# State-space scan in a decoder kernel: the rows of C by a transfer through memory, 1/A in the adding matrices, the logarithm on ScalarE

## The edit

The C rows of a batch (16 by 256) are written from SBUF to memory, and read back once per chunk: four of them, 1024 columns, to each of the 128 partitions (512 KB), into four buffers in turn. VectorE's product with C reads that buffer and no longer PSUM. The four spreading matmuls per chunk are gone, and the matrices of the adding matmuls are ident times 1/A of the state (still f32, 128x128), where ident itself stood. ln(1 + u) is one ScalarE activation, where there were four squares on ScalarE and five VectorE instructions. The second split of C (C_parts, one ScalarE and one VectorE instruction per batch) is gone, and some PSUM banks are given out anew, so that a few waits fall away.

```diff
-        SEL = sb("SEL", [64, 16, P], F32R)
+        SEL = sb("SEL", [P, 16, P])
+        def C_columns(t):
+            return big[:, 4096 + 1024 * (t % 4):5120 + 1024 * (t % 4)]
+        c_rows = nc.dram_tensor("c_rows", (B, 16, S), F32, kind="Internal").ap()
...
+            def scan_rows(b):
+                sp.wait_ge(sem("L2a_bc"), 2 * b + 2)
+                sp.dma_start(c_rows[b], C_rows(b)).then_inc(sem("L2a_C_rows"), 16)
+
+            def scan_columns(t):
+                b, c = t // 4, t % 4
+                if c == 0:
+                    sp.wait_ge(sem("L2a_C_rows"), 16 * (b + 1))
+                if t >= 2:
+                    sp.wait_ge(C_landed(t), 16 * (t // 2))
+                if t >= 4:
+                    sp.wait_ge(sem("L2a_hc"), t - 3)
+                sp.dma_start(C_columns(t).rearrange("p (k c) -> p k c", k=4),
+                             c_rows[b, 4 * c:4 * c + 4, :].unsqueeze(0).broadcast_to([P, 4, S])).then_inc(C_landed(t), 16)
...
+                if s == "L1f":
+                    scan_rows(0)
+                    scan_columns(0)
+                    scan_columns(1)
+                    sp.wait_ge(sem("y"), before("L2a", "y"))
+                    scan_columns(2)
+                    scan_columns(3)
+                if s == "L2a":
+                    scan_rows(1)
+                    for t in range(4, 4 * B):
+                        scan_columns(t)
+                        if t % 4 == 2 and t // 4 + 1 < B:
+                            scan_rows(t // 4 + 1)
...
-                    for k in range(4):
-                        mm = nc.tensor.matmul(PS[:, CB + k // 2, (k % 2) * S:(k % 2 + 1) * S], SEL[:, 4 * c + k, :], C_parts(b),
-                                              start=True, stop=True)
-                    mm.then_inc(sem(f"{n}_C"), 1)
...
-                        mm = nc.tensor.matmul(PS[:, YB, 0:S], ident, chunk("h", t)[:, k * S:(k + 1) * S],
+                        mm = nc.tensor.matmul(PS[:, YB, 0:S], SEL[:, 4 * c + k, :], chunk("h", t)[:, k * S:(k + 1) * S],
                                               start=False, stop=c == 3 and k == 3)
...
-                for k in range(first, first + 2):
-                    nc.scalar.activation(squares[:, k, :], u_of(b), ACT.Square, bias=log_shift[:, k:k + 1], scale=LOG_SCALE)\
-                      .then_inc(sem("L2a_q"), 1)
+            def scan_logarithm(b):
+                act.wait_ge(sem("L2a_u"), 2 * b + 2)
+                nc.scalar.activation(u_of(b), u_of(b), ACT.Ln, bias=onesf[:, 0:1]).then_inc(sem("L2a_log"), 1)
...
-                        ins = nc.vector.scalar_tensor_tensor(series, squares[:, i - 1, :], LOG_PARTS[i - 1][1], series,
-                                                             ALU.add, ALU.mult)
...
-                line.step(nc.vector.scalar_tensor_tensor(z_of(b), z_of(b), 0.0, series, ALU.max, ALU.subtract))
+                line.step(nc.vector.scalar_tensor_tensor(z_of(b), z_of(b), 0.0, u_of(b), ALU.max, ALU.add))
...
-                    dve.wait_ge(sem(f"{n}_C"), t + 1)
-                    nc.vector.tensor_tensor(h, h, flat(PS[:, 4:6, :]), ALU.mult).then_inc(sem(f"{n}_hc"), 1)
+                    dve.wait_ge(C_landed(t), 16 * (t // 2 + 1))
+                    nc.vector.tensor_tensor(h, h, C_columns(t), ALU.mult).then_inc(sem(f"{n}_hc"), 1)
```

More of the change, by code:

```diff
@@ L144, in weight_columns @@
     add("L2a", "L2a_last", 1)
-    add("L2a", "L2a_highs", 1)
-    add("L2a", "L2a_lows", 1)
-    add("L2a", "L2a_state", 16)
     add("L2a", "L2a_D", 1)
@@ L221 @@
 W_X_AT, W_V_AT, W_Y_AT, W_LAST = -5, -4, 4, 5
-SCAN_X, SCAN_PROJECT, SCAN_STEP_SIZE, SCAN_U, SCAN_RATIO, SCAN_SERIES, SCAN_DT = -9, -8, -7, -6, -5, -4, -3
+SCAN_X, SCAN_PROJECT, SCAN_STEP_SIZE, SCAN_U, SCAN_DT = -9, -8, -7, -6, -3
 SCAN_START, SCAN_CROSS, SCAN_Y, SCAN_OUT, SCAN_STATS, SCAN_DONE = -2, 2, 4, 6, 7, 8
@@ L230 @@
 STAGES = ORDER
-LOG_ROOT, LOG_SCALE = 2.4194707425046156, 0.48723226089924426
-LOG_PARTS = ((-0.9918850628266984, 0.2904928761906005), (-0.5069436691520021, 0.7378365641687619),
-             (0.07727219974878878, 0.686452519544989), (0.5119895265136734, 0.20871187744273326))
 TURNED = [s for s in ORDER if s in ATTNS and ATTNS[s].turned_scores]
@@ L529, in step_size, with C_rows, C_landed @@
             return KT[:, 4 + b % 2, :]
-        def C_parts(b):
-            return KS[0:64, 0, b % 4, :]
+        def C_rows(b):
+            return OT[32:48, b % 4, :]
+        def C_columns(t):
+            return big[:, 4096 + 1024 * (t % 4):5120 + 1024 * (t % 4)]
+        def C_landed(t):
+            return sem(f"L2a_C{t % 2}")
         def CB_rows(b):
@@ L541, in z_of @@
             return OT[:, 6 + b % 2, :]
-        low_rank, series = OT[64:128, 4, :], xs[:, :, :].rearrange("p j c -> p (j c)")
+        low_rank = OT[64:128, 4, :]
         crossed, summed_x = (XB[:, k, :, :].rearrange("p j d -> p (j d)") for k in range(2))
@@ L553, in first_decay @@
             return KT[:, 7, 232:248]
-        def result_bank(b):
-            return 4 if b == B - 1 else 7
         def u_of(b):
             return (OT[:, 5, :], KT[:, 6, :])[b % 2]
-        diag, most, log_shift = KT[:, 7, 0:P], KT[:, 7, P:P + 1], KT[:, 7, P + 1:P + 5]
-        squares = masks[:, :].rearrange("p (k c) -> p k c", k=4)
-        inverse_rest, inverse_parts = On[0:64, 0, 0:P], On[0:64, 0, P:2 * P]
+        diag, most = KT[:, 7, 0:P], KT[:, 7, P:P + 1]
+        inverse_A = On[:, 0, 0:16]
         def slot_x(e):
@@ L1851, in scan_turn_x @@
                     pe.wait_ge(sem("L2a_u"), 2 * b - 1)
[L1852 to L1855, removed]
                 if b < B:
@@ L1965, in L2a @@
                 n = "L2a"
[L1966 to L1975, removed]
-                    for k in range(4):
-                        mm = nc.tensor.matmul(PS[:, CB + k // 2, (k % 2) * S:(k % 2 + 1) * S], SEL[:, 4 * c + k, :], C_parts(b),
-                                              start=True, stop=True)
-                    mm.then_inc(sem(f"{n}_C"), 1)
+                RESULT_BANK, CROSS_BANK, YB = 4, 5, 6
                 def summed(t):
@@ L1988, in summed @@
                     for k in range(4):
-                        mm = nc.tensor.matmul(PS[:, YB, 0:S], ident, chunk("h", t)[:, k * S:(k + 1) * S],
+                        mm = nc.tensor.matmul(PS[:, YB, 0:S], SEL[:, 4 * c + k, :], chunk("h", t)[:, k * S:(k + 1) * S],
                                               start=False, stop=c == 3 and k == 3)
                     mm.then_inc(sem(f"{n}_summed"), 1)
[L1993 to L1996, removed]
                 def cross(b):
-                    bank_free(b)
-                    nc.tensor.matmul(PS[:, 7, 0:S], w_rows(f"{n}_AT", 32, 48), CB_rows(b), start=True, stop=True)\
+                    pe.wait_ge(sem(f"{n}_rows"), 2 * b + 1)
+                    if b:
+                        pe.wait_ge(sem(f"{n}_y_read"), 2 * b - 1)
+                    nc.tensor.matmul(PS[:, CROSS_BANK, 0:S - 1], w_rows(f"{n}_AT", 32, 48), CB_rows(b)[:, 0:S - 1], start=True, stop=True)\
                       .then_inc(sem(f"{n}_turned_out"), 1)
@@ L2004, in result @@
                     pe.wait_ge(sem(f"{n}_y_read"), 2 * b + 2)
-                    if b < B - 1:
-                        bank_free(b + 1)
+                    if b:
+                        pe.wait_ge(sem(f"{n}_out"), b)
                     for j in range(2):
-                        mm = nc.tensor.transpose(PS[:, result_bank(b), S + j * P:S + (j + 1) * P], summed_x[:, j * P:(j + 1) * P], ident)
+                        mm = nc.tensor.transpose(PS[:, RESULT_BANK, j * P:(j + 1) * P], summed_x[:, j * P:(j + 1) * P], ident)
                     mm.then_inc(sem(f"{n}_turned_out"), 1)
                 scan_turn_x(2)
-                spread_c(0)
+                pe.wait_ge(sem("var"), before(n, "var"))
                 for _ in range(10):
@@ L2016, in L2a @@
                 for t in range(4 * B + 1):
-                    if 0 < t < 4 * B:
-                        spread_c(t)
                     if t:
@@ L2548, in scan_projected @@
                 if b >= 4:
[L2549 to L2552, removed]
+                    act.wait_ge(sem("L2a_C_rows"), 16 * (b - 3))
+                nc.scalar.activation(C_rows(b), PS[0:16, 7, 0:S], ACT.Identity, bias=w_rows("L2a_bfront", 0, 16))
                 nc.scalar.activation(low_rank, PS[64:128, 7, 0:S], ACT.Identity, bias=w_rows("L2a_bfront", 64, 128))\
@@ L2558, in scan_small_exponential @@
                 if b >= 2:
-                    act.wait_ge(sem("L2a_series"), b - 1)
                     act.wait_ge(sem("L2a_dt"), b - 1)
@@ L2564, in scan_small_exponential @@
                 nc.scalar.activation(u_of(b), u_of(b), ACT.Exp, scale=-1.0).then_inc(sem("L2a_u"), 1)
-            def scan_squares(b, first):
+            def scan_logarithm(b):
                 act.wait_ge(sem("L2a_u"), 2 * b + 2)
-                if b:
-                    act.wait_ge(sem("L2a_series"), b)
```

(51 more changed lines are left out.)

## What the kernel has to compute

```python
proj = x @ W_in + b_in                    # the 16 B and the 16 C of each position
dt = clip(softplus((x @ W_dt1 + b_dt1) @ W_dt2 + b_dt2), 1e-7, 1e6)   # (B, S, 128)
decay[b, s, d, n] = exp(dt[b, s, d] * A[d, n])
state[s] = decay[s] * state[s - 1] + (decay[s] - 1) / A[d, n] * B[b, s, n] * x[b, s, d]
y[b, s, d] = sum_n(state[b, s, d, n] * C[b, s, n]) + D[d] * x[b, s, d]
x = layernorm(x + y)
```

## The kernel as it stood

| | |
|---|---|
| median of 3 runs | 1720.66 us (1709.7 to 1728.14) |
| profiled execution | 1728.67 us, span 1726.8 us |
| TensorE matmul / weight load | 1509.5 us (87%) / 1083.3 us (63%) |
| VectorE | 1231.5 us (71%) |
| ScalarE | 997.9 us (58%) |
| GpSimd | 594.2 us (34%) |
| chain that ended last, by engine | PE 49%, DVE 13%, POOL 13%, issue 12%, ACT 11%, DMA 1% |
| first to last scan instruction (L3524) | 775.2 to 955.0 us |
| product with C (L3528) | 32 instructions of 1.22 us |
| weights loaded during 640 to 1020 us | transfers of 2449.5, 1538.0 and 300.0 KB: 9.3, 6.4 and 2.9 us to landing |

### Its profile

The page is one execution under the profiler, slowest core; times in us unless marked ns, Lnnn a source line. Parts: engine busy times, 40 slices in busy tenths (PEclk is TensorE's granted clock), DMA queues, the critical chain, the costliest instruction groups (busy, mean ns, idle before and its releaser), DMA issues.

```text
span 1726.8 us, 34149 instructions
## 1 busy us (share of the span) xinstructions
PE 1509.5 (87%) x12661; PEld 1083.3 (63%) x12661; DVE 1231.5 (71%) x2790; ACT 997.9 (58%) x2035; POOL 594.2 (34%) x800
## 2 busy tenths in 40 slices
PE   6588878789998898789999899998889999989975
PEld 5344436678787555567788667665549984755542
DVE  1688864697776798447888577758844448659888
ACT  4499943367666577356766255547754443157765
POOL 2455535578887021342222223220001111511223
PEclk9799979899999999989999999999988999799985
DMA  3200121200000000000000100000000000000000
GB/s 134 112 14 13 38 93 37 63 10 2 1 1 1 2 2 2 8 14 25 1 1 1 59 2 2 2 13 2 2 2 1 1 10 1 1 19 2 2 1 25
DMA packets 14788, 31.08 MB, mean 18 GB/s; under 512 B 1537, under 2 KB 10017, under 8 KB 13857
## 3 DMA queue, kind: packets, MB, share of 16 engines
q1 hardware_dynamic: 13602, 26.81, 4.5%
q0 software_dynamic: 1024, 2.10, 0.4%
HBM read 22.60 MB, written 6.29 MB: 17 GB/s over the span
## 4 chain that ended last, share of the span: by engine, by line
PE 49%; DVE 13%; POOL 13%; issue 12%; ACT 11%; DMA 1%; SPq 0%; POOLq 0%; DVEq 0%; ACTq 0%
PE PS L1488 5%; PE PS L1541 4%; POOL big L866 4%; ACT big L2361 4%; PE PS L1813 3%; DVE negmax L2938 3%; PE PS L1802 3%; POOL big L854 3%; PE PS L1891 3%; ACT big L2339 2%; PE PS L1989 2%; PE PS L1563 2%; POOL big L862 2%; PE PS L1391 2%; PE PS L1467 2%
## 5 line engine op out<-in xcount | busy, mean ns | idle before, releaser
L2339 ACT ACTIVATE big<-PS 128x1024 f32<-128x1024 f32 (+1 forms) x256 | 249.3, 974 | 157.4 <-PE PS L1495 156.9
L2938 DVE TENSOR_REDUCE negmax<-PS 128x4 f32<-128x1024 f32 x192 | 234.8, 1223 | 57.6 <-PE PS L1488 52.9
L1488 PE MATMUL PS<-KS,QS 32*128 32x256 f32 (+1 forms) x1152 | 133.4, 316 | 33.5 <-DVE negmax L2938 21.0
L1488 PEld LDWEIGHTS PS<-KS,QS 32*128 32x128 f32 x1152 | 87.3, 186 | 106.7 <-ACT big L2339 76.1
L740 POOL TENSOR_TENSOR rstd<-veps,mhalf 128x2 f32<-128x2 f32 x72 | 51.4, 714 | 249.5 <-DVE veps L2812 240.0
L1495 PE MATMUL PS<-QS,KS 32*128 32x256 f32 (+1 forms) x1152 | 133.8, 319 | 1.4 <-ACT big L2339 1.4
L1541 PE MATMUL PS<-big,V 128*32 128x256 f32 (+1 forms) x2048 | 133.6, 379 | 0.3 <-DVE V L3030 0.3
L766 POOL TENSOR_TENSOR res<-resb,XB 128x256 f32<-128x256 f32 x24 | 17.4, 727 | 254.7 <-ACT resb L2425 254.7
L2957 DVE SCALAR_TENSOR_TENSOR QT<-PS,wint 128x1024 f32<-128x1024 f32 x64 | 77.3, 1220 | 17.7 <-PE PS L1433 17.0
L808 POOL TENSOR_SCALAR KT<-QT 128x1024 f32<-128x1024 f32 x64 | 66.6, 1040 | 66.5 <-DVE QT L2957 63.3
L1495 PEld LDWEIGHTS PS<-QS,KS 32*128 32x128 f32 x1152 | 84.7, 187 | 5.5 <-issue 3.7
(11 more groups left out here) (498 smaller groups left out, 4086.4 us busy)
## 6 DMA issues: line engine op xcount, KB each, us to landing
W<-in_wpack SPq DMA_DIRECT2D x1, 4180.0 KB, 14.0
W<-in_wpack SPq DMA_DIRECT2D x1, 2560.0 KB, 8.7
W<-in_wpack SPq DMA_DIRECT2D x1, 2449.5 KB, 9.3
y_rows<-one_more SPq DMA_DIRECT2D x1, 2048.0 KB, 9.4
masks<-in_mask SPq DMA_DIRECT2D x8, 256.0 KB, 2.9
x_rows<-x_tok SPq DMA_DIRECT2D x16, 128.0 KB, 2.0
W<-in_wpack SPq DMA_DIRECT2D x1, 1538.0 KB, 6.4
x_tok<-in_x SPq DMA_DIRECT2D x1, 1024.0 KB, 4.8
```

Of the source, the lines that this page charges most:

```text
L1488: mm = nc.tensor.matmul(PS[:, MAXB[half], o], QS[r, bm % 2, tm, j * P:(j + 1) * P], KS[r, bm % 2, tm, k], start=not a.causal, stop=last)
L2339: nc.scalar.activation(PX[:, T % 2, 2 * p:2 * p + 2, 0:cols], PS[:, exp_banks(g)[0]:exp_banks(g)[0] + 2, 0:cols], ACT.Exp, scale=a.scale). ...
L2938: ins = nc.vector.tensor_reduce(negmax[:, h:h + 2, :].rearrange("p h j -> p (h j)"), banks.rearrange("p h (j k) -> p (h j) k", j=2), AX.X, ...
```

## A guess before measuring

TensorE was taken to set the pace of the scan, with VectorE limiting once per batch. Gains of 21 + 4 = 25 us, less 2 for waits that move elsewhere, gave 1698 us, range 1686 to 1713 us.

## On the chip

Change in run time: -1.4%.

The changed kernel takes 1698.02 us (median of 5 runs, 1689.23 to 1702.66), the kernel before 1716.77 us over its 5 runs (1709.7 to 1728.14). These two medians lie 18.8 us apart. The ratio over all runs is 0.9861 with a 95% interval of 0.9819 to 0.9904: 1.4% faster, about 24 us (16 to 31). In what follows, a gain in us for a whole launch is worked out from such a ratio.

What follows compares the result with a forecast made beforehand.

Steps and rivals of the forecast that it cites:

- the total: Whole launch: 1698 us predicted, range 1686 to 1713 us, with chance 0.64 for faster by over 1%.
- 32 x 0.67 = 21 us, all on the chain: Scan stage, TensorE: removing four spreading matmuls in each of 32 chunks, 0.67 us per chunk, saves 21 us.
- I count 4 us: Scan stage, VectorE: some 2.9 us less work per batch gives back part of TensorE's 1.1 us idling, 4 us.
- the table loads: ScalarE, if Exp and Ln don't share a table: two loads per batch, 16 x 1.28 = 20 us.
- the transfers of C cost nothing: Scan stage: 512 KB per chunk, asked for up to four chunks ahead, should land in 3 to 5 us; nothing counted.
- the adding matmuls cost the same with 1/A in their weights: Scan stage, TensorE: the matmuls adding the states, 1.9 us per chunk, only change their weights and cost the same.

## Review

### Why the prediction was right in total, and wrong in its parts

The main cause of the gain is that two engines, TensorE and VectorE, were relieved in one change: the 128 matmuls that spread C went off TensorE and the five-instruction logarithm went off VectorE. Over whole launches each part paid by itself. The C part alone (C by transfer, 1/A in the adding matrices, the old logarithm kept) brought about 14 us (ratio 0.9919, 0.9888 to 0.9951), the logarithm alone about 11 us (0.9935, 0.9903 to 0.9966), and both together about 24 us (0.9861, 0.9819 to 0.9904): within these intervals the two simply add up, though the intervals are wide enough to hide a gap of several us.

In a steady batch, one batch in the middle of the scan at full clock, they don't. It took 23.32 us before, 23.06 us with the C part alone, 22.40 us with the logarithm alone and 20.86 us with both, which is 0.26, 0.92 and 2.46 us less. Two things are behind that gap. Each engine was close to the length of a batch (TensorE busy 22.2 of 23.3 us, VectorE 20.1), so the one held the batch when the other was relieved. And with the C part alone VectorE lost 1.49 us per batch to GpSimd's products, for 0.34 us before; in a batch in which one of the two delays was missing the same kernel took 22.36 us. How much of the gap is the one and how much the other isn't separated.

- **Right: the total.** It forecast 1698 us, a gain of 23; measured were 1698.02 us, ratio 0.9861 (0.9819 to 0.9904). The exact hit is luck: two of its terms were off in opposite directions, 21 us for C where 14 were measured and 4 us for the logarithm where 11 were, and single runs of the changed kernel lie between 1689 and 1703 us.
- **Wrong: "32 x 0.67 = 21 us, all on the chain".** This step priced the four spreading matmuls per chunk at their whole time, because they stood on the chain of waits in the kernel before. It failed: taken away alone they brought about 14 us over the launch (8 to 19), 9.0 us in the touched stages, from the first SiLU to the last scan instruction (237.8 for 246.8 us, with 41.0 us at TensorE's lower clock level for 30.7), and 0.26 us in a steady batch; put back as useless work into the changed kernel, they cost 9.1 us in the touched stages (229.2 for 220.1 us), 5 us by the ratios, and 1.19 us in a steady batch. VectorE was busy 20.1 of 23.3 us and, at the step where the series, the softplus and the normalisation meet between two scans, it became the limit as soon as TensorE was not: in the kernel with the C part alone no TensorE work was left on the chain of a steady batch.
- **Wrong: "I count 4 us" for the shorter VectorE work.** The logarithm alone, paying for its own table loads, brought about 11 us over the launch (6 to 17). In the touched stages it was 14.6 us (232.2 for 246.8 us), of which an estimated 6 are the clock, at its lower level for 17.1 us instead of 30.7. The term was sized as the 1.1 us of TensorE's idling per batch, of which it took a part; a steady batch gave 0.92 us, eight of them about 7. It was also taken as the small extra to the matmuls' gain, while in a steady batch most of the matmuls' gain came only with it.
- **Half right: the table loads.** They were named as the way to lose 20 us and left out of the sum. They came, 15 of them at 1.28 us. With the matmuls still there, TensorE was busy 22.2 of 22.4 us and none of the loads was on the chain, so they cost at most 0.2 us a batch; in the changed kernel they are on the chain, and an activation that needs no other table in the logarithm's place made a batch 0.83 us shorter (20.03 for 20.86) and the touched stages 6.6 us, up to 3 of them by the clock. The 2.56 us of loads per batch thus cost a third of themselves: with them gone, TensorE, busy 19.0 of 20.0 us, holds most of the batch. They are one thing that the predicted sum lacked on the minus side. The other is VectorE's instruction that GpSimd holds up, on the chain of the changed kernel with 0.85 us per batch, of which 0.34 us were there before.
- **Right: the transfers of C cost nothing.** 32 of 512 KB landed in 3.3 to 5.1 us, median 3.7, within the 3 to 5 forecast, and no wait of VectorE is put down to them. What the queue waited for was free buffers (126.9 us in all for VectorE's products).
- **Right: the adding matmuls cost the same with 1/A in their weights:** eight of them take 1.89 us in one piece of the changed kernel's timeline and 1.99 us before, at a full clock in both.

### What to carry to other kernels

The chain of waits prices work only until the next engine takes over: before its rows are summed, put the busy time of every engine in one steady period beside the period, and cap the gain by the distance to the second engine and by where that engine's work bunches up. When two engines are both near the period, a steady batch can make either change look nearly worthless alone (0.26 and 0.92 us here, 2.46 us together) while whole launches show both (14 and 11 us of 24): look at both measures before dropping one. A single trace has its own share of the lower clock (13.7 to 41.0 us of the same stages here), so put the granted clock beside every stretch that is compared. A table switch on ScalarE costs what ScalarE's slack doesn't cover, so look at the slack after the change, not before it (at most 0.2 us of a batch here beside a busy TensorE, and 0.83 us when TensorE had been relieved).

### What was not expected of the hardware

VectorE's instructions with two SBUF inputs were held up while GpSimd ran a product of SBUF operands. In the changed kernel the first softplus instruction (L3416) takes 1.28 us where its twin takes 0.43, and it ends at 854.69 us, which is within 0.15 us of the end of GpSimd's product (853.37 + 1.04 = 854.41 us, begun just before it) plus 0.43 us for its own work. The timelines of VectorE and of GpSimd:

```profile
853.41 1.28 DVE L3416 SCALAR_TENSOR_TENSOR OT<-OT,KT 128x256 f32<-128x256 f32 x1
854.72 0.43 DVE L3417 SCALAR_TENSOR_TENSOR KT<-OT,KT 128x256 f32<-128x256 f32 x1
```
```profile
840.79 0.71 POOL L932 TENSOR_TENSOR KT<-KT 128x16 f32<-128x16 f32 x1 [0.89 <-issue]
841.58 0.22 POOL L934 TENSOR_TENSOR KT<-KT 128x16 f32<-128x16 f32 x1
...
853.37 1.04 POOL L911 TENSOR_TENSOR QT<-x_tok,rt 128x512 f32<-128x512 f32 x1 [4.01 <-PE PS L1912]
```

It goes the other way too: since the product with C reads SBUF on both sides (L3490, 840.20 to 841.43 us in the changed kernel), GpSimd's small product at 840.79 takes 0.71 us; in the kernel before, where C came from PSUM, the same product took 0.22 us. The scan, which reads one operand from PSUM, kept its 2.28 us under GpSimd's work. The Trainium skill (GPSIMD Engine Reference, 1. Specifications) says that GpSimd shares its SBUF interfaces with VectorE and contends with VectorE instructions that have two SBUF inputs; these rows agree, with 0.85 us for VectorE and 0.49 us for GpSimd. On the chain of the changed kernel this is up to 0.85 us of a batch. Where GpSimd's product falls decides which instructions pay, and how much: without table loads it is the second softplus step (1.15 us) and not the first, and with the C part alone VectorE loses 1.49 us of a steady batch. Whether another order of the two engines would give it back wasn't tried.
